# Reordering slots 0 to 5 of a pipelined cross-attention and ternary FFN kernel: loads behind transposes, a ternary pair one slot later, x statistics sooner, paced dummy matmuls

## The edit

In SyncE's list the transposes of a slot now stand ahead of the loads of tiles and FFN weights. `next_rows` (the x statistics), GpSimd's `x_norm`, `x_hi` and `x_lo` come earlier in a slot. `attention_lo` moves from the next slot into its own, the low half of the output weight behind it. Of the ternary work, group sum p+2 comes ahead of the values product, `ternary_clip(p + 3)` moves to the next slot, and the last pair (15) moves from slot 4 into slot 5, where the last FFN product of tile 0 goes behind the output projection. The dummy matmuls are more, and are issued in small groups, each behind a wait for a row maximum, a probability or a half of q's rows. The scales of the FFN are worked out later in slot 2.

```diff
--- before.py
+++ after.py
@@ -351,43 +351,43 @@
             transpose_k(0)
             load_ternary(2)
             transpose_x(1)
+            transpose_k(1)
+            transpose_q(1)
+            transpose_x(2)
+            transpose_at(0)
             load_tile(3, 3)
             load_ternary(3)
-            transpose_k(1)
-            transpose_q(1)
-
-            transpose_x(2)
-            transpose_at(0)
+
+            transpose_k(2)
+            transpose_q(2)
+            transpose_x(3)
+            transpose_at(1)
             load_tile(4, 0)
             load_ternary(4)
-            transpose_k(2)
-            transpose_q(2)
 
             load_ternary(5)
-            transpose_x(3)
-            transpose_at(1)
+            transpose_k(3)
+            transpose_q(3)
+            transpose_x(4)
+            transpose_at(2)
             load_tile(5, 1)
             load_ternary(6)
-            transpose_k(3)
-            transpose_q(3)
             transpose_x1(0)
 
             transpose_x1(1)
-            transpose_x(4)
-            transpose_at(2)
             load_ternary(7)
-            load_tile(6, 2)
             transpose_k(4)
             transpose_q(4)
             transpose_at(3)
             transpose_x(5)
-
-            load_tile(7, 3)
+            load_tile(6, 2)
+
             transpose_x1(2)
             transpose_k(5)
             transpose_q(5)
             transpose_at(4)
             transpose_x(6)
+            load_tile(7, 3)
             transpose_x1(3)
             for t in range(J + 1, NT + 1):
                 s = t - 1
@@ -616,35 +616,50 @@
                 for _ in range(n):
                     nc.tensor.matmul(mix_ps[:, 0:384], group_mean[:, :], warm_rows, start=True, stop=True)
 
+            def warm_tops(t):
+                for b in range(3):
+                    pe.wait_ge(top_ready, 4 * t + b + 1)
+                    warm(3)
+
+            def warm_to_rows(t):
+                pe.wait_ge(qhi_ready, t + 2)
+                warm(4)
+                pe.wait_ge(qlo_ready, t + 2)
+                warm(9)
+
             def first_slot():
                 scores(0)
                 pe.wait_ge(attn_set, 6)
                 ternary_pair(1)
-                warm(3)
+                warm_tops(0)
                 tops_t(0)
                 warm(4)
                 scores_t(0)
                 early_context(0)
-                warm(6)
+                warm(8)
                 next_keys(0)
                 next_queries(0)
                 values(0)
                 next_values(0)
                 pe.wait_ge(attn_ready, 1)
                 ternary_pair(2)
-                warm(6)
+                warm(4)
+                warm_to_rows(0)
 
             def early_slot(t):
                 p = 4 * t - 1
                 scores(t)
                 ternary_pair(p)
-                warm(4)
+                warm_tops(t)
                 tops_t(t)
                 if t == 1:
-                    warm(2)
+                    warm(4)
                 scores_t(t)
                 early_context(t)
                 ternary_pair(p + 1)
+                if t == 1:
+                    pe.wait_ge(phi_ready, 4 * t + 1)
+                    warm(3)
                 next_keys(t)
                 if t == 2:
                     pe.wait_ge(fc_top_part, 1)
@@ -652,22 +667,21 @@
                 next_queries(t)
                 if t == 2:
                     pe.wait_ge(fc_top_ready, 1)
+                ternary_pair(p + 2)
                 values(t)
                 next_values(t)
                 project_out(t - 1)
-                ternary_pair(p + 2)
-                warm(4)
                 ternary_pair(p + 3)
-                warm(4)
+                warm_to_rows(t)
 
             def middle_slot(t):
                 s = t - 1
                 n = 2 * HALVES + 6 * (t - 3)
                 scores(t)
                 ternary_half(n)
-                warm(5)
+                warm_tops(t)
                 tops_t(t)
-                warm(2)
+                warm(4)
                 scores_t(t)
                 early_context(t)
                 ternary_half(n + 1)
@@ -700,12 +714,16 @@
                 scores(t)
                 ffn_down(s - LAG, range(4, 12), mix_ps)
                 tops_t(t)
-                ffn_down(s - LAG, range(12, 15), mix_ps)
+                first = 14 if s == J else 15
+                ffn_down(s - LAG, range(12, first), mix_ps)
                 scores_t(t)
-                ffn_down(s - LAG, range(15, 16), mix_ps)
+                if s > J:
+                    ffn_down(s - LAG, range(first, M), mix_ps)
                 if s % 2 == 0:
                     square_sums(s - LAG)
                 project_out(s)
+                if s == J:
+                    ffn_down(0, range(first, M), mix_ps)
                 if more:
                     next_keys(t)
                 if s == J:
@@ -977,13 +995,13 @@
                 ternary_abs(3)
                 k_hi(1)
                 query_squares(1)
-                attention_hi(0)
+                ternary_sign(3)
                 q_hi(1)
                 v_hi_of(1)
                 context_hi(2, 0)
-                ternary_sign(3)
+                x_hi(2)
+                attention_hi(0)
                 raw_scale(2)
-                x_hi(2)
                 ternary(4)
                 context_total(3, 1)
 
@@ -992,41 +1010,30 @@
                 raw_scale(p)
                 top_pairs(t)
                 tops(t)
-                if t == 1:
-                    ternary_abs(5)
-                else:
-                    ternary_sign(8)
+                ternary_abs(p + 2)
                 softmax(t)
                 raw_scale(p + 1)
                 key_squares(t + 1)
-                if t == 1:
-                    ternary_sign(5)
-                else:
-                    ternary_abs(9)
+                ternary_sign(5 if t == 1 else 8)
                 k_hi(t + 1)
                 query_squares(t + 1)
-                attention_hi(t)
+                raw_scale(p + 2)
                 q_hi(t + 1)
+                x_hi(t + 2)
                 v_hi_of(t + 1)
                 context_hi(t + 2, t % 2)
-                if t == 1:
-                    ternary(6)
-                else:
+                ternary_abs(p + 3)
+                if t == 2:
                     normed_hi(0)
-                    ternary_sign(9)
-                    ternary_abs(10)
-                raw_scale(p + 2)
-                x_hi(t + 2)
-                if t == 1:
-                    ternary_abs(7)
-                else:
-                    ternary_sign(10)
+                attention_hi(t)
+                ternary_sign(p + 3 if t == 1 else p + 2)
                 raw_scale(p + 3)
                 context_total(t + 3, (t + 3) % 2)
                 if t == 1:
-                    ternary_sign(7)
+                    ternary(7)
                     ternary_abs(8)
                 else:
+                    ternary_sign(10)
                     normed_hi(1)
                     ternary(11)
                     ternary_abs(12)
@@ -1437,10 +1444,13 @@
 
                 context_max(t, t % 2, t // 2 + 1)
 
-            def ffn_scales():
+            def ffn_top():
 
                 dve.wait_ge(fc_top_spread, 1)
                 nc.vector.tensor_reduce(fc_top_all[:, :], mix_ps[:, 0:P], AX.X, ALU.max).then_inc(fc_top_ready, 1)
+
+            def ffn_scales():
+
                 dve.wait_ge(fc_top_ready, 1)
                 chain(nc.vector.tensor_scalar(tmp_c[:, 1:2], fc_top_all[:, :], TERNARY_CLIP, D * X_SCALE / R_MAX, ALU.max, ALU.mult))
                 chain(nc.vector.reciprocal(relu_scale[:, :], tmp_c[:, 1:2]))
@@ -1477,70 +1487,71 @@
                 probs_lo(0, 2)
                 k_out(1)
                 probs_lo(0, 3)
+                next_rows(2)
+                q_out(1)
                 ternary_clip(1)
-                q_out(1)
-                weight_lo(3)
                 k_lo(1)
                 attention(0, 0)
                 attention(0, 1)
                 q_lo(1)
                 v_lo_of(1)
+                x_lo(2)
                 context_lo(2, 0)
-                next_rows(2)
+                attention_lo(0)
+                weight_lo(3)
                 ternary_mask(1)
                 ternary_products(1)
-                ternary_clip(2)
 
             def early_slot(t):
                 s, p = t - 1, 4 * t - 1
                 score_tops(t)
-                x_lo(t + 1)
+                ternary_clip(p - 1)
+                ternary_mask(p - 1)
                 tops_t(t)
                 if t == 2:
                     nc.vector.tensor_reduce(fc_top[:, :], fc_ps, AX.X, ALU.max).then_inc(fc_top_part, 1)
-                attention_lo(t - 1)
-                ternary_mask(p - 1)
+                ternary_signed(p - 1)
                 context_top(t + 2)
                 context_scale(t + 2)
                 probs_lo(t, 0)
-                ternary_signed(p - 1)
```

(70 more changed lines are left out.)

## The program it belongs to

```python
def reference(x, ctx, ...):
    # x, ctx: (32, 128, 512)
    # block 1: x = x + tanh(g_xattn) * xattn(layernorm(x), ctx)
    def rms_norm(x, w, eps=1e-6):
        xf = x.astype(jnp.float32)
        y = xf * jax.lax.rsqrt(jnp.mean(xf * xf, axis=-1, keepdims=True) + eps)
        return y.astype(x.dtype) * w
    ...
    ctx_img = context[:, :IMG_LEN]          # IMG_LEN = 257, so all 128 rows; ctx_txt is empty
    q = rms_norm(linear(x, q_w, q_b), norm_q_w).reshape(B, L, NH, HD)      # 16 heads of 32
    k_img = rms_norm(linear(ctx_img, k_img_w, k_img_b), norm_k_img_w).reshape(B, -1, NH, HD)
    v_img = linear(ctx_img, v_img_w, v_img_b).reshape(B, -1, NH, HD)
    img_x = attention(q, k_img, v_img)
    ...
    return linear(out, o_w, o_b)
    # block 2: x = x + tanh(g_ffn) * ffn(layernorm(x))
    def _ternary_weight(w, group_size):     # groups of 64
        wb = w.astype(jnp.bfloat16)
        wg = wb.reshape(-1, group_size)
        scale = jnp.clip(jnp.mean(jnp.abs(wg), axis=-1, keepdims=True), 1e-08, None)
        q = jnp.clip(jnp.round(wg / scale), -1.0, 1.0)
        ...
    w1 = _ternary_weight(W_fc, GROUP)       # (2048, 512)
    h = jnp.einsum('bsd,hd->bsh', x, w1)
    h = jnp.square(jax.nn.relu(h))
    hn = _rms_norm(h)
    w2 = _ternary_weight(W_proj, GROUP)
    return jnp.einsum('bsh,dh->bsd', hn, w2)
```

## The kernel as it stood

| what | value |
|---|---|
| median of 3 runs | 1024.83 us (1024.51 to 1025.28) |
| profiled execution, its own time | 1025.21 us |
| its span | 1023.4 us |
| TensorE busy | 946.7 us (93%) |
| ScalarE busy | 726.0 us (71%) |
| VectorE busy | 683.2 us (67%) |
| GpSimd busy | 567.3 us (55%) |

### One profiled run, no edit

One profiled execution on the slowest core, in us unless ns is written; L12 is line 12 of the kernel. 1 busy time (PEld: TensorE's weight loads), 2 busy tenths in 40 slices (PEclk: granted clock), 3 DMA queues, 4 the chain that ended last, 5 costly groups with the idle time before them and its releaser, 6 DMA issues.

```text
span 1023.4 us, 26241 instructions
## 1 busy us (share of the span) xinstructions
PE 946.7 (93%) x10038; PEld 571.3 (56%) x10038; DVE 683.2 (67%) x1320; ACT 726.0 (71%) x1253; POOL 567.3 (55%) x616
## 2 busy tenths in 40 slices
PE   4777856969999999999999999999999999999998
PEld 1333434535666666566566666666566565666664
DVE  6878767766767777676767677767767676766400
ACT  5866666747778777777777777777777777777673
POOL 1223135345766656665657676565666565766484
PEclk9868778889999999999999999999999999999999
DMA  8543352223443333333343334343333434332100
GB/s 297 155 104 94 85 132 62 43 52 84 74 74 83 69 79 72 71 75 76 84 84 84 74 74 83 76 72 73 72 71 79 84 84 84 54 63 53 43 22 31
DMA packets 184589, 82.44 MB, mean 81 GB/s; under 512 B 170000, under 2 KB 170000, under 8 KB 182928
## 3 DMA queue, kind: packets, MB, share of 16 engines
q1 hardware_dynamic: 184464, 80.77, 35.6%
HBM read 30.67 MB, written 8.39 MB: 38 GB/s over the span
## 4 chain that ended last, share of the span: by engine, by line
PE 74%; issue 1%; DVE 1%; DMA 1%; POOL 1%; ACT 0%; SPq 0%; DVEq 0%; POOLq 0%; ACTq 0%
PE mix_ps L468 10%; PE mix_ps L469 9%; PE up_pair L455 9%; PE up_pair L456 9%; PE score_ps L426 6%; PE score_ps L425 6%; PE score_ps L424 6%; PE tr_a L424 2%; PE tr_a L425 2%; PE tr_a L426 2%; PE score_ps L541 2%; PE score_ps L517 2%; PE score_ps L455 1%; PE up_pair L478 1%; PE score_ps L456 1%
## 5 line engine op out<-in xcount | busy, mean ns | idle before, releaser
L456 PE MATMUL up_pair<-ft,w 128*128 128x256 f16 x960 | 214.5, 273 | 0.0
L455 PE MATMUL up_pair<-ft,w 128*128 128x256 f16 x960 | 214.4, 272 | 0.0
L1776 POOL TENSOR_TENSOR k_weighted<-k_raw,qk_norm 128x512 f32<-128x512 f32 x32 | 41.8, 1305 | 247.8 <-DVE k_raw L1275 246.3
L468 PE MATMUL mix_ps<-w,big 128*128 128x512 bf16 x464 | 177.2, 382 | 0.0
L469 PE MATMUL mix_ps<-w,big 128*128 128x512 bf16 x464 | 176.6, 381 | 0.0
L1790 POOL TENSOR_TENSOR big<-h_sb,big 128x512 f16<-128x512 f32 x128 | 154.6, 1208 | 18.8 <-ACT h_sb L853 11.2
L1800 POOL TENSOR_TENSOR hh_sum<-hh_sum,hh_sb 128x512 f32<-128x512 f32 x112 | 154.8, 1382 | 3.6 <-ACT hh_sb L866 3.6
L931 ACT ACTIVATE score_ps<-score_ps,log_p,exp_scale 128x512 f32<-128x512 f32 x128 | 95.6, 747 | 59.6 <-PE score_ps L544 59.6
L1191 DVE TENSOR_TENSOR p_lo<-score_ps,p_hi 128x512 f16<-128x512 f32 x128 | 88.1, 689 | 45.9 <-ACT p_hi L797 45.8
L455 PEld LDWEIGHTS up_pair<-ft,w 128*128 128x128 bf16 x960 | 93.8, 98 | 17.1
L456 PEld LDWEIGHTS up_pair<-ft,w 128*128 128x128 bf16 x960 | 93.8, 98 | 14.3
(11 more groups left out here) (232 smaller groups left out, 2349.6 us busy)
## 6 DMA issues: line engine op xcount, KB each, us to landing
x_sb<-in_x SPq DMA_DIRECT2D x32, 256.0 KB, 3.2
ctx_sb<-in_ctx_t SPq DMA_DIRECT2D x32, 256.0 KB, 2.8
out<-out_sb SPq DMA_DIRECT2D x32, 256.0 KB, 2.0
big<-in_w_fc_t SPq DMA_DIRECT2D x4, 1024.0 KB, 5.6
big<-in_w_proj_t SPq DMA_DIRECT2D x4, 1024.0 KB, 5.6
big<-in_wq_t SPq DMA_DIRECT2D x1, 1024.0 KB, 7.8
big<-in_wk_t SPq DMA_DIRECT2D x1, 1024.0 KB, 9.9
big<-in_wv_t SPq DMA_DIRECT2D x1, 1024.0 KB, 10.3
```

The lines of the kernel that those rows point to most:

```text
L455: nc.tensor.matmul(dst[:, half], w, ft[i][:, c, :], start=(c == 0), stop=False)
L456: last = nc.tensor.matmul(dst[:, half], w, ft[i][:, C + c, :], start=False, stop=(c == C - 1))
L468: nc.tensor.matmul(dst[:, :], ht_hi[i][:, row], w2[:, m, :], start=(m == 0), stop=False)
```

## On the chip

Faster: a run takes 1.7% less time than it did.

| what | before | after |
|---|---|---|
| median | 1024.89 us (1024.51 to 1025.28) | 1007.52 us (1006.05 to 1008.22) |
| ratio, with 95% interval | | 0.9829 (0.9812 to 0.9846) |
| span of the profiled execution | 1023.4 us | 1005.9 us |
| TensorE busy | 946.7 us | 943.4 us |
| VectorE, ScalarE, GpSimd busy | 683.2, 726.0, 567.3 us | 681.0, 725.4, 563.8 us |

The account below looks back on a forecast made before the run. The prediction took TensorE to bound the kernel from slot 5 on, and a chain over all engines in slots 1 to 5. Its terms, 4 + 3 + 4 + 4 + 3 - 3 = 15 us, gave 1010 us, range 1001 to 1020.

Parts of the forecast that it names:

- the frame: From slot 5 on TensorE is full, 27.00 of 27 us, so what the first slots save reaches the end one for one.
- The pair out of the tail ahead of slot 5: VectorE's tail ahead of slot 5's maxima, where TensorE idles 7.77 us: the last ternary pair leaves it, 4 us gained.
- The statistics sooner in slots 3 and 4: Slot 4's group sum waited 6.79 us for ScalarE's abs, behind a late xn copy; earlier statistics and norm gain 4 us.
- The statistics sooner for slot 3's group sum: The group sum after slot 3's scores waited 5.22 us for ScalarE's abs; earlier x statistics and norm gain 3 us.
- The transposes ahead of the loads: Slot 3's scores waited 5.17 us for a transpose issued behind a weight load; transposes going first gain 4 us.
- The loads that come later: Loads leave later and ScalarE, in order, may wait for them ahead of its softmax: minus 3 us.
- The rival outcome of the forecast: Late loads behind four transposes stall ScalarE 6 us each in slots 2, 3 and 4, leaving 1028 us; chance of slower 0.07.
- The paced dummies: Paced dummy matmuls on TensorE keep more of the key projections at 2.4 GHz: 3 us gained, their own cost near 0.

## Looking back

### Why the prediction was right in its sum and wrong in half of its steps

The forecast was 1010 us (1001 to 1020) by a sum of 15 us; 1007.5 us came, 17.4 us less than before. In what follows, the maxima of a slot are the row maxima of its attention scores, and their time is the start of their transpose on TensorE. What the forecast said of the frame held: TensorE is full from slot 5 on (39.00 us of 39 in the changed kernel), so the time saved ahead of slot 5's maxima, 15.6 us, came through to the end. 1.9 us more lie behind them, where kernels with the same lists differ by 1.7 us.

**Main cause.** Two moves make the result. Put alone into the kernel before, the last ternary pair in slot 5 and the early x statistics in slots 3 and 4 gave 1009.07 us, 14.8 of the 17.4 us, and brought slot 5's maxima forward by 15.3 of the 15.6 us. The pair alone gave 7.2 us, and taking it back out of the changed kernel cost 7.7 us. Making the statistics late again in slots 3 and 4 cost 12.6 us; adding them to the kernel with the pair alone gave 7.7 us. Both act on the lists of VectorE and ScalarE ahead of the next slot's maxima: before the change, the time from slot 4's maxima to slot 5's was 40.1 us, with TensorE idle for 7.77 us in one piece, and after it 29.7 us.

**The pair out of the tail ahead of slot 5: 4 us forecast, 7.2 to 7.7 us measured (5.1 to 5.8 us of it between the maxima of slots 4 and 5).** The mechanism was right and the size off. The forecast took a part of the idle time of 7.77 us. But in that tail the products of the pair and the low half of x1 ran slower than such operations do when GpSimd is idle: with the pair put back, three products and the low half took 1.64 us each and not 0.69 us, since GpSimd was at its own SBUF work then, and clip, products and low half took from 198.53 to 205.59 us, 7.1 us, in place of some 3.4 us (an estimate: 0.66 + 4 x 0.69). The kernel before shows the same, 6.5 us from 209.42 to 215.95 us. In slot 5 the pair costs nothing that shows: the time from slot 5's maxima to slot 6's is 28.9 us with it and 29.5 us in the kernel before.

**The statistics sooner in slots 3 and 4: 4 us forecast, for slot 4's group sum; 8.9 us measured by the maxima, 7.7 to 12.6 us by the whole times.** The mechanism was right and the size off. In the kernel before, ScalarE waited 26.2 us for GpSimd's `xn` between 60 and 250 us, 7.01 us of it ahead of slot 4's maxima and 3.37 us ahead of slot 5's, and in the changed kernel these waits are gone. The forecast counted the wait of slot 4's group sum (6.79 us, now 3.57 us) and left out the same wait ahead of slot 5, where VectorE lost 3.86 us at the low half of x (`x_lo`), and everything behind it as much. Late statistics cost 5.3 us between slots 3 and 4 and 3.6 us between slots 4 and 5; put into the kernel with the pair alone, early ones gave 5.3 and 3.7 us.

**The statistics sooner for slot 3's group sum: 3 us forecast, and 2.1 us gained there by all parts together.** The wait was there, and larger than the forecast said: ScalarE stood 8.63 us for `xn`, and VectorE, through it, 3.98 us ahead of slot 3's maxima. It is gone, but its place was taken: ScalarE then waited 6.53 us for a context and 4.22 us for a transpose of x1, and the group sum waited 13.39 us where it had waited 5.22 us. It ran at 136.38 us for 139.03 us. No run moves the statistics of slots 0 to 2 alone, so their own price stays open.

**The transposes ahead of the loads: 4 us forecast for slot 3, none measured there.** This step failed. Slot 3's scores did start 10.2 us sooner, but with the queue's list put back to its old order slot 2 to 3 took 37.2 us, against 37.1 us with the new one. The wait of 5.17 us was real but did not end last. Already in the kernel before, the scores were done at 133.8 us and VectorE came to the maxima at 137.35 us, because of the wait for `xn`; in the changed kernel VectorE came to them 9.6 us after the scores were done. The 36.4 us that SyncE's queue waited for Signs were still there (36.5 us) in the kernel with the two main parts alone. What the order does give is in slot 1. A load waits for the low half of the output weight, and the change also moves this half back. From slot 0's maxima to slot 1's it took 27.0 us with the old order and the half early, 32.4 us with the old order and the half late, since q's transpose then stood behind that load and the scores waited 10.52 us for it, and 26.1 us with both moved. So this part mostly repairs what another part of the same change would break, and with all of the queue's list put back the kernel took 1012.2 us.

**The loads that come later: 3 us forecast against the change, more measured as waits.** ScalarE waited 21.2 us in all for contexts (7.06 us in slot 2, 6.53 us in slot 3), for which it had not waited before, and 4.22 us for a transpose of x1. The rival outcome of the forecast, ScalarE stalled for 6 us each in slots 2, 3 and 4 and 1028 us in the end, had these waits right in slots 2 and 3 (2.58 us in slot 4), but not what they cost, as they came where waits for `xn` had been. How much of them reached the chain is known only in part. In slot 3 they ended last: VectorE had the maxima ready at 135.1 us, and the group sum, released by ScalarE, ran at 136.38 us. From slot 1's maxima to slot 2's, a wait of 4.22 us for `xn` went and one of 7.06 us came, and 0.4 us were gained; from slot 2's to slot 3's, 8.63 us went and 6.53 and 4.22 us came, and 2.1 us were gained. With the old order of the queue slot 1 to 2 was 1.0 us shorter. A kernel with the context loads alone put forward was not tried, so the price of just these stays open.

**The paced dummies: 3 us forecast, 4.0 us measured.** With the old dummies the kernel took 1010.35 us. The number is near and the picture was not. They hold the clock in slot 2 (0.90 for 0.74 between 90 and 123 us), and slot 2 to 3 takes 3.4 us less with them. They also stand in TensorE's way, three behind each row maximum: slot 2's maxima come 2.4 us later with them, nearly all of it in slot 0. At slot 5's maxima 1.4 us are left of the gain. The two spans differ by 3.1 us, 1.7 us of it in the stretch where both kernels have the same lists, so what the dummies give lies between 1.4 and 4.0 us as far as these runs show.

That the sum came near was luck: its errors cancelled. The two parts that made the result, the pair and the statistics of slots 3 and 4, were forecast at 4 + 4 = 8 us and gave 14.8 us. The rest (slot 3's group sum, the transposes, the dummies, less the late loads) was forecast at 3 + 4 + 3 - 3 = 7 us and adds 2.7 us by the ratios and 0.3 us by slot 5's maxima.

### What to carry to other kernels

Where a wait of an engine that runs its list in order is taken away, look for the next thing in its list before counting the gain: here ScalarE's waits for a norm (26.2 us) made room for waits for loads (21.2 us), and the maxima of a slot whose scores started 10.2 us sooner came 1.4 us sooner (139.64 for 141.03 us). Two waits in a row on one engine don't add up to a gain when each comes from another engine: look for the one that would end last without the other. Work that no one needs soon goes out of the tail ahead of a stage and into a stage in which another engine is the bound: moving one of 16 weight pairs in this way took 7 us off the end. And when a change is made of parts that lean on each other, undoing a part measures the repair too: the old queue order cost 6.8 us against the changed kernel, though two other parts alone gave all but 2.7 us of the result.

### What the runs showed of the hardware

VectorE's `TENSOR_TENSOR` of 128x1024 bf16 in SBUF took 0.69 us when GpSimd was idle and 1.64 us in a row of GpSimd's `TENSOR_TENSOR`; GpSimd's own went from 1.16 to 1.60 us and from 1.27 to 1.71 us. This is from the kernel with the last ternary pair put back ahead of slot 5. Their starts alternate: VectorE's at 199.22, 200.79, 202.46 and 204.03 us, GpSimd's at 200.28, 201.84, 203.52 and 205.08 us. A VectorE product ends (200.86 us), a GpSimd operation that had started at 200.28 us ends at 201.88 us, and the next product, counted from 200.79 us, ends at 202.43 us. That reads as taking turns, each instruction's time holding the wait for the other's. The Trainium skill, in "SBUF — State Buffer", section "SBUF: two separate sides", says that VectorE with two SBUF inputs and GpSimd reading SBUF share one port pair under an exclusive lock which is held for the whole instruction, so that the other is blocked and not merely slowed. By that rule two operations of 0.69 and 1.16 us would take turns of about 1.85 us as an estimate; the traces show one of each in 1.57 to 1.67 us, so they agree with the turns, and the measured turn is a little shorter. `TENSOR_REDUCE` from PSUM took 0.62 us apiece (four in 2.47 us) beside the same GpSimd work, no longer than with GpSimd idle (2.48 us, in slot 3 of the changed kernel).
